# Two stages of a vision state-space kernel: statistics before weights, and time steps loaded first

## The chip, the cores and the metric

The kernel runs on one core of a Trainium2 chip. Five engines work side by side on their own instruction streams: TensorE (PE, matrix products; PEld are its weight loads), VectorE (DVE), ScalarE (ACT), GpSimd (POOL) and SyncE (SP, which here only issues transfers). They meet only through semaphores. Data moves between the chip's large memory and the on-chip memory by DMA. The metric is the device time of one execution in microseconds; a kernel's time is the median over its runs.

## What is computed

Two residual blocks follow each other on an image tensor of 4 x 64 x 64 x 96, each on a group-normalised input (32 groups of 3 channels, statistics over the whole image). The change touches the second block, which is computed by the fourth and the fifth stage (and finished by a sixth):

```python
x = x + first_block(_gn(x), ...)          # stages a, b, c
u = _gn(x)                                # mean and variance of each group and image
zxbcdt = u @ W_in                         # 96 -> 518 channels
z, xBCdt = zxbcdt[..., :192], zxbcdt[..., 192:]
xb = silu(depthwise_conv3x3(xBCdt, conv_w) + conv_b)      # 326 channels
dirs = [xb, transposed xb, and both reversed]             # four scan directions
dt = softplus(dts + dt_bias);  A = -exp(A_logs)
y = _ssd(xs, dt, A, Bs, Cs, 128) + xs * Ds                # state-space scan in chunks
out = sum of the four directions, back in image order
g = out * silu(z);  g = g * rsqrt(mean(g * g) + 1e-5) * norm_w
x = x + g @ W_out
```

## The kernel before

The program is six stages, written as blocks with every wait set by hand; nothing reorders it. At the end of a stage all engines meet, so each stage begins with idle engines and its own loads. The order in which an engine's program is written is the order in which it runs.

**The fourth stage, `stage_d`.** For each of the 4 images it normalises the input, multiplies by `W_in` and convolves, 16 blocks of 1,024 pixels in all (`n` = 0 to 15, four per image). Input product and 3x3 convolution are one matrix product: the kernel that fuses both (`wide`, made from `win` and `convk`) is transformed for pairs of neighbouring columns, and each float32 operand is cut in a high and a low part, so that one output group is 9 matmuls. A block has three channel tiles, `TILES`, of 128, 128 and 70 channels (`m` = 0, 1, 2; 4 groups of 9 matmuls each, in the order `ORDER`), and two gate tiles (`m` = 3, 4, weights `zide`). Before the first matmul stand two chains of set-up work. One makes the weights: five loads on SP (`ident`, `gavg`, `win`, `convk`, `bias`, semaphore `w_in`), then on DVE for each tile a product (L1448), `pair_weights` (L122 to L128) and `cut_in_two` (L98 to L101), with `fused_ready` raised by each tile and by the gates; scratch space is in `raw` and `bits`. The other makes the first image's input: SP loads `x1` (1.5 MB, L1244), DVE takes statistics (`gather` L1460, `fold` L1464, `spread`, `floor`, `invert` to L1481) with two small group averages on PE by `gavg` and a root on ACT; ACT scales the image into `xn` (L1368); POOL forms column differences in `raw` (`pair_inputs`, L139 to L142, for block 0, then on for later blocks as buffers come free); DVE cuts them (`lower_bits` L1488, `lower` L1495), ACT copies the upper part (`upper` L1375); PE starts (L1309). On DVE all weights stand ahead of the statistics; PE, ACT, DVE and POOL each wait for all five loads or for all weights.

From then on DVE adds up PE's four groups of each tile: `both` (L1507, L1508) after the second group, `one` (L1517) after the third and the fourth. PE may write a group of the next tile only when DVE (or ACT, for the first) has taken the same PSUM bank's group of this tile.

**The fifth stage, `stage_e`.** Four passes (`bo`: two image pairs by two scan orders). A pass begins with a prologue on the time steps `dtr` (loaded by `raw_times`, L1721, in pieces of 24 bytes): softplus on DVE and ACT, cumulative sums on PE by masks in `consts`, exponentials. Then 63 state steps: POOL weighs tokens (`weigh`, L1803) that SP loads into three slots `t1` (`load1`, L1739, 4 transfers per two steps), PE multiplies them (`states`, L1862), DVE carries the state (`decay` L2065, `gain` L2074). PE can run up to four steps ahead of DVE, which is how many PSUM banks it has for them, and POOL three ahead of PE. A slot is loaded again when PE has used it. Then 64 output steps follow. `lef` and `rig` are six pairs of operand tiles for those, whose fixed part is cast from `places` on DVE (L2001, L2002); a transfer (`places_in`) later writes their moving part. SP's program in the first pass: `consts`, `places`, three small tables, `dtr`, a wait for the 12 casts (`placed`), `load1` of three slots, `channels` (4 transfers of 1 MB, `bt` and `ct`), then on with `load1`.

Of the kernel before, what the change touches and what calls it, by code (L numbers as in the profile page):

```python
# [12 lines left out]
P = 128  # L13
B, H, W, C = 4, 64, 64, 96
# [1147 lines left out]
def stage_d(nc, io, scr):  # L1162

    TILES = [(0, P), (P, P), (2 * P, CONV - 2 * P)]
    with ExitStack() as ctx:
# [27 lines left out]
        convk = ev[0][0:C].rearrange("c m s -> c (m s)")[:, 0:9 * CONV].rearrange("c (k n) -> c k n", k=9)  # L1193

        def room(tile, rows, n):
            return tile.rearrange("c v r j -> c (v r j)")[:, 0:rows * n]

        w_in, x1_in, fused_ready, border, xn_ready = (sem(n) for n in ("w_in", "x1_in", "fused_ready", "border", "xn_ready"))
# [11 lines left out]
        LOADS = 5  # L1210
# [22 lines left out]
        with nc.Block() as block:  # L1233
            @block.sync
            def _(sp):
                for dst, src in ((ident[:], io["consts"][:, 0:P]), (gavg[:], io["gavg"]), (win[:], io["win2"]),
                                 (convk, io["convk2"].rearrange("(a t) c -> a t c", a=1).broadcast_to([C, 9, CONV])),
                                 (bias[:], io["conv_b2"])):
                    sp.dma_start(dst, src).then_inc(w_in, 16)
# [13 lines left out]
                load(0)  # L1253
                for n, m in WORK:
# [19 lines left out]
            def _(pe):  # L1274
                pe.wait_ge(w_in, 16 * LOADS)
# [9 lines left out]
                def turn(n, q):  # L1285
                    k = TURNS * n + q
                    pe.wait_ge(activated, 5 * (n + 1))
# [44 lines left out]
                pe.wait_ge(fused_ready, 4)  # L1332
# [22 lines left out]
            def _(act):  # L1355
                act.wait_ge(w_in, 16 * LOADS)
# [34 lines left out]
                def silu(n, m):  # L1391
                    act.wait_ge(summed, summed_by(n, m, 3 if m < 3 else 1))
# [46 lines left out]
            def _(dve):  # L1439
                own = Plain(setup)  # L1440
                dve.wait_ge(w_in, 16 * LOADS)
                for m, (c0, cn) in enumerate(TILES):
                    if m:
                        dve.wait_ge(fused_ready, m)
                    fused = room(raw[0][:], 9, cn).rearrange("c (k n) -> c k n", k=9)
# [915 lines left out]
```

## Time and profile before

| | us |
|---|---|
| median of 3 runs | 3223.07 (3222.32 to 3228.9) |
| profiled execution, its own time | 3229.43 |
| span of its trace | 3227.6 |
| fourth stage, in the trace | 1317.4 to about 1938.9 |
| fifth stage, in the trace | from 1938.9 |

The profile is one execution. Its time is 1.83 us more than its span (what lies around the program), and 6.4 us above the median of the runs. Times below are microseconds from the start of the span. In a row of the order of time, the first number is the start, the second the length, `xN` how many instructions are merged, and the bracket at the end says how long the engine had been idle before and what ended that.

### The profile page before, as it was taken

Reading aid. Unit: us, or ns where it says so; the run is one execution under the profiler, and the core shown is the slowest. Engines: PE = TensorE matmul, PEld = TensorE weight load, DVE = VectorE, ACT = ScalarE, POOL = GpSimd, SP = SyncE. Lnnn points to the kernel's source line nnn. Section 1 sums busy time; section 2 is a strip of 40 time slices with the busy share of each in tenths; the row PEclk is TensorE's granted clock in tenths of the full one; section 3 lists DMA queues with packets and bytes.
Section 4 is the critical chain, followed back from the end, with each engine's and each line's share of the span. In section 5 each row is a group of like instructions: output and inputs, shape, how many; then the busy total and the mean of one; then the engine's idle time right before and its main releaser. Section 6 shows DMA issues by size and latency. Waiting matters only on the chain. (4 is left out here: it accounts for less than half of the span.)

```text
span 3227.6 us, 51156 instructions
## 1 busy us (share of the span) xinstructions
PE 2722.6 (84%) x17792; PEld 1670.5 (52%) x17792; DVE 2328.2 (72%) x3457; ACT 1122.2 (35%) x1902; POOL 714.2 (22%) x908
## 2 busy tenths in 40 slices
PE   5999958999999799289999984797699589669787
PEld 3555533444444333067677762454466355446587
DVE  5555559999999778645555546897877789777655
ACT  3444334333443043234344331133033123203376
POOL 3220200000000000111021103685522468542100
PEclk9999979999999899689999997898899799889878
DMA  3323231111110277313232228644745754554499
GB/s 90 100 88 104 71 99 46 40 42 50 40 33 20 61 192 211 89 40 99 66 106 66 96 93 198 147 108 113 192 94 123 190 132 108 143 151 101 120 309 266
DMA packets 378937, 357.92 MB, mean 111 GB/s; under 512 B 118744, under 2 KB 308144, under 8 KB 378096
## 3 DMA queue, kind: packets, MB, share of 16 engines
q1 hardware_dynamic: 319312, 318.14, 37.0%
q10 hardware_dynamic: 59392, 36.74, 3.9%
q8 instruction: 138, 2.26, 0.3%
q14 instruction: 95, 0.78, 0.1%
HBM read 218.15 MB, written 136.58 MB: 110 GB/s over the span
## 5 line engine op out<-in xcount | busy, mean ns | idle before, releaser
L718 PE MATMUL b_V<-b_hp,b_diag 128*128 128x512 f32 x1280 | 564.6, 598 | 14.6 <-ACT b_hp L793 14.6
L1309 PE MATMUL d_m<-d_cut,d_wide 96*128 96x512 f32 (+1 forms) x1728 | 448.4, 410 | 18.2 <-DVE d_cut L1495 18.2
L1961 ACT ACTIVATE e_Pm<-e_eps 128x384 f32<-128x384 f32 x512 | 223.3, 488 | 605.4 <-PE e_eps L1873 561.3
L718 PEld LDWEIGHTS b_V<-b_hp,b_diag 128*128 128x128 f32 x1280 | 242.7, 190 | 312.2 <-issue 292.7
L1309 PEld LDWEIGHTS d_m<-d_cut,d_wide 96*128 96x128 f32 (+1 forms) x1728 | 298.6, 178 | 112.1 <-issue 18.2
L887 DVE SCALAR_TENSOR_TENSOR b_acc<-b_hp,b_wv,b_acc 128x1024 f32<-128x1024 f32 x256 | 328.2, 1282 | 7.6
L275 PE MATMUL a_m<-a_cut,a_wide 96*96 96x512 f32 x1152 | 282.7, 398 | 16.1 <-DVE a_cut L463 16.1
L1803 POOL TENSOR_TENSOR e_xw<-e_t,e_wst 128x384 f32<-128x384 f32 x252 | 231.8, 941 | 268.6 <-DMA e_t<-scr_tm 177.6
L275 PEld LDWEIGHTS a_m<-a_cut,a_wide 96*96 96x96 f32 x1152 | 184.9, 163 | 105.4 <-issue 20.8
L2082 DVE TENSOR_TENSOR e_Wm<-e_Pm 128x384 f32<-128x384 f32 x256 | 169.7, 663 | 83.8 <-PE e_yps L1903 62.0
L1891 PE MATMUL e_inps<-e_H,e_ct 64*64 64x384 f32 x1024 | 223.7, 514 | 1.4 <-DVE e_H L2074 1.4
L1903 PE MATMUL e_yps<-e_t,e_Wm 64*64 64x32 f32 x6144 | 216.9, 217 | 3.7 <-DVE e_acc L2102 3.7
L1903 PEld LDWEIGHTS e_yps<-e_t,e_Wm 64*64 64x64 f32 x6144 | 208.6, 137 | 5.3 <-DVE e_Wm L2088 4.0
L1430 POOL MEMSET d_xn<- 96x4356 f32 x1 | 3.7, 3725 | 868.2 <-POOLq L2285 868.2
L1862 PE MATMUL e_yps<-e_xw,e_t 64*64 64x192 f32 x992 | 125.6, 389 | 82.9 <-issue 82.4
L2065 DVE TENSOR_TENSOR e_tmp<-e_H,e_cd 128x384 f32<-128x384 f32 x252 | 181.9, 722 | 10.7 <-ACT e_cd L1981 2.7
L1862 PE MATMUL e_inps<-e_xw,e_t 64*64 64x192 f32 x1024 | 125.7, 380 | 49.3 <-issue 48.8
L1873 PE MATMUL e_eps<-e_rig,e_lef 128*128 128x384 f32 x512 | 157.6, 389 | 4.6 <-ACT e_Pm L1961 3.5
L1873 PEld LDWEIGHTS e_eps<-e_rig,e_lef 128*128 128x128 f32 x512 | 76.6, 189 | 152.6 <-issue 144.7
L2088 DVE TENSOR_TENSOR e_Wm<-e_Wm,e_cbps 128x384 f32<-128x384 f32 x256 | 141.8, 554 | 8.9
L1862 PEld LDWEIGHTS e_yps<-e_xw,e_t 64*64 64x64 f32 x992 | 82.1, 158 | 120.5 <-DMA e_t<-scr_tm 75.8
L2095 DVE TENSOR_TENSOR e_I<-e_inps,e_ein 128x384 f32<-128x384 f32 x256 | 140.8, 550 | 0.4 <-PE e_inps L1891 0.4
(245 smaller groups left out, 4408.3 us busy)
## 6 DMA issues: line engine op xcount, KB each, us to landing
e_t<-scr_tm SPq DMA_DIRECT2D x512, 128.0 KB, 3.0
scr_tm<-d_tok SPq DMA_DIRECT2D x32, 1036.0 KB, 4.5
e_t<-scr_tm SPq DMA_DIRECT2D x512, 48.0 KB, 2.4
scr_ys<-e_acc ACTq DMA_DIRECT2D x512, 48.0 KB, 2.3
f_y<-scr_ys SPq DMA_DIRECT2D x64, 384.0 KB, 5.3
scr_xs<-a_y SPq DMA_DIRECT2D x32, 384.0 KB, 3.0
scr_zs<-a_z SPq DMA_DIRECT2D x32, 384.0 KB, 3.5
b_xs<-scr_xs SPq DMA_DIRECT2D x48, 256.0 KB, 4.5
```

What stands on the lines that cost most here:

```text
L275: last = pe.matmul(m_ps[v][0:HALF, :], wide[e][:, dy, v, h * HALF:(h + 1) * HALF], cut[f][n % 2][:, v, dy:dy + BROWS, :], start=(dy == 0 a ...
L718: last = pe.matmul(V[i % 2][:, q * BLK:(q + 1) * BLK], diag[:, g, m, :], window(k, col, c * CROWS + q * ROWS, ROWS), start=(m == 0), stop= ...
L887: chain.up(dve.scalar_tensor_tensor(acc[i % 2][:], v, w, acc[i % 2][:], MUL, ADD))
L1309: last = pe.matmul(m_ps[v][0:cn, :], wide[e][:, dy, v, c0:c0 + cn], cut[f][n % 2][:, v, dy:dy + BROWS, :], start=(dy == 0 and (e, f) == CU ...
L1803: pool.tensor_tensor(xw[n % 3][:], t1[m % SLOTS][:, sources(r), 0:X].rearrange("p d (h c) -> p d h c", h=NH), both(wst[:, :, r:r + 1, :]), ...
L1862: last = pe.matmul(s_ps[r % 4][HALVES[e], d * DI:(d + 1) * DI], t1[m % SLOTS][HALVES[e], sources(r), X:X + NS][:, d], xw[n % 3][HALVES[e], ...
L1873: last = pe.matmul(e_ps[d][:, 0:NH * W], lef[z][:, u, :], rig[z][:, u, d * NH * W:(d + 1) * NH * W], start=True, stop=True)
L1891: last = pe.matmul(in_ps[k % 2][HALVES[e], 0:2 * DI], chan(ct, bo % 2, i, e), H[HALVES[e], i].rearrange("p d c -> p (d c)"), start=True, s ...
L1903: last = pe.matmul(y_ps[k % 2][HALVES[e], h * HD:(h + 1) * HD], Wm[n % 2][HALVES[e], h, :], t2[n % RING][HALVES[e], h * HD:(h + 1) * HD], ...
L1961: last = act.activation(Pm[n % 2][:, d, :], e_ps[d][:, 0:NH * W], ACT.Exp)
L2065: dve.tensor_tensor(tmp[r % 2][:].rearrange("p d (h c) -> p d h c", h=NH), ends(r).rearrange("p d (h c) -> p d h c", h=NH), cd[:, r].unsqu ...
L2082: dve.tensor_tensor(Wm[n % 2][:].rearrange("p h t -> p (h t)"), Pm[n % 2][:, 0], Pm[n % 2][:, 1], ADD).then_inc(w_step, 1)
```

## The change

In the fourth stage SP loads `gavg` and the first image ahead of the weights, `ident` last. On DVE the statistics come first; the kernels of tile 0 are made after them, those of tile 1 after the first block has been cut, those of tile 2 and of the gates after the first block's tile 0 has been added up. PE, ACT and POOL wait for what they need in place of everything: PE for `gavg`, then in block 0 for the kernels of each tile at that tile. Scratch space moves from `raw` and `bits` to the evacuation buffers `ev`, so that POOL may form its differences while weights are made. In the fifth stage SP loads the three small tables and the time steps first, then `consts` and `places`; SP's wait for the casts moves to just ahead of the first `places_in`; the casts move from ahead of the prologue to state steps 4 to 9, one pair each. No instruction is added or dropped.

```diff
@@ stage_d
-        convk = ev[0][0:C].rearrange("c m s -> c (m s)")[:, 0:9 * CONV]...
+        convk = ev[0][0:C].rearrange("c m s -> c (m s)")[:, 2 * BIG:2 * BIG + 9 * CONV]...
+        bench = ev[1][0:C].rearrange("c m s -> c (m s)")
...
-        LOADS = 5
+        LOADS = 4
...
             def _(sp):
-                for dst, src in ((ident[:], ...), (gavg[:], ...), (win[:], ...), (convk, ...), (bias[:], ...)):
-                    sp.dma_start(dst, src).then_inc(w_in, 16)
+                sp.dma_start(gavg[:], io["gavg"]).then_inc(groups_in, 16)
...
                 load(0)
+                for dst, src in ((win[:], ...), (convk, ...), (bias[:], ...), (ident[:], ...)):
+                    sp.dma_start(dst, src).then_inc(w_in, 16)
...
             def _(pe):
-                pe.wait_ge(w_in, 16 * LOADS)
+                pe.wait_ge(groups_in, 16)
...
                 def product(n, m, k):
+                    if n == 0 and k == 0:
+                        pe.wait_ge(fused_ready, m + 1)
...
                 def gate(n, m, k):
+                    if n == 0 and k == 0:
+                        pe.wait_ge(fused_ready, 4)
...
-                pe.wait_ge(fused_ready, 4)
...
             def _(act):
-                act.wait_ge(w_in, 16 * LOADS)
...
                 def silu(n, m):
+                    if n == 0 and m == 0:
+                        act.wait_ge(w_in, 16 * LOADS)
...
             def _(pool):
                 pool.memset(xn[:], 0.0).then_inc(border, 1)
-                pool.wait_ge(fused_ready, 4)
...
             def _(dve):
-                dve.wait_ge(w_in, 16 * LOADS)
-                for m, (c0, cn) in enumerate(TILES):
+                def kernels(m):
...
                 invert(0)
+                kernels(0)
                 for i in range(2):
                     lower_bits(0, i)
                 for i in range(2):
                     lower(0, i)
+                kernels(1)
                 for n, m in WORK:
+                    if (n, m) == (0, 1):
+                        kernels(2)
+                        gate_kernels()
@@ stage_e
             def _(sp):
-                sp.dma_start(consts[:]...).then_inc(w_in, 16)
-                sp.dma_start(places[:], io["places"]).then_inc(w_in, 16)
                 for dst, name in ((bias, "dt_bias"), (rate, "A_logs"), (skip, "D2")):
-                    sp.dma_start(...).then_inc(w_in, 16)
+                    sp.dma_start(...).then_inc(rates_in, 16)
...
                 raw_times(0)
-                sp.wait_ge(placed, 12)
+                sp.dma_start(consts[:]...).then_inc(w_in, 16)
+                sp.dma_start(places[:], io["places"]).then_inc(places_come, 16)
...
                         if g == 18:
+                            sp.wait_ge(placed, 12)
                             places_in(bo, 0)
...
             def _(pe):
-                pe.wait_ge(w_in, 16 * 5)
-                pe.wait_ge(placed, 12)
+                pe.wait_ge(w_in, 16)
...
                     for m in range(2):
                         pe.wait_ge(bc_in[m], 32 * (pr + 1))
+                    pe.wait_ge(placed, 12)
                     decay_args(bo, 0)
...
             def _(dve):
-                for k in range(3):
-                    for u in range(2):
-                        dve.tensor_copy(lef[k][:, u, :], places[:, 0:P]).then_inc(placed, 1)
-                        dve.tensor_copy(rig[k][:, u, :], places[:, P:]).then_inc(placed, 1)
...
+                        if bo == 0 and 4 <= r < 10:
+                            place(r - 4)
```

How the orders move. First SP's queue at the head of the fourth stage; `d_x` is the image, `d_ev` holds `convk`. Before:

```order
L1239 DMA d_ident<-in_consts 128x128
L1239 DMA d_gavg<-in_gavg 96x96
L1239 DMA d_win<-in_win 96x518
L1239 DMA d_ev<-in_convk 96x2934
L1239 DMA d_bias<-in_conv_b 128x3
L1244 DMA d_x<-scr_x 96x8x512 x2
```

Now:

```order
L1238 DMA d_gavg<-in_gavg 96x96
L1243 DMA d_x<-scr_x 96x8x512
L1256 DMA d_win<-in_win 96x518
L1256 DMA d_ev<-in_convk 96x2934
L1256 DMA d_bias<-in_conv_b 128x3
L1256 DMA d_ident<-in_consts 128x128
```

The image has moved from sixth to second place. Next DVE at the head of the fourth stage; the statistics end in `d_small`, `d_cut` are the first block's cut inputs, `d_t` its first sums. Before:

```order
L1448 TENSOR_TENSOR d_raw<-d_ev,d_win 96x630
...
L101 TENSOR_TENSOR d_zide<-d_win,d_bits 96x192
L1460 BN_STATS d_stats<-d_x 96x6 x8
L1464 BN_AGGR d_mv<-d_stats 96x2
...
L1481 SCALAR_TENSOR_TENSOR d_small<-d_zp,d_small 96x1
L1488 TENSOR_SCALAR d_bits<-d_raw 96x1152 x2
L1495 TENSOR_TENSOR d_cut<-d_raw,d_bits 96x1152 x2
L1507 TENSOR_TENSOR d_t<-d_c,d_m 128x512
```

Now:

```order
L1472 BN_STATS d_stats<-d_x 96x6 x8
...
L1493 SCALAR_TENSOR_TENSOR d_small<-d_zp,d_small 96x1
L1459 TENSOR_TENSOR d_ev<-d_ev,d_win 96x1152
...
L101 TENSOR_TENSOR d_wide<-d_ev 96x12x128
L1500 TENSOR_SCALAR d_bits<-d_raw 96x1152 x2
L1507 TENSOR_TENSOR d_cut<-d_raw,d_bits 96x1152 x2
L1459 TENSOR_TENSOR d_ev<-d_ev,d_win 96x1152
...
L1519 TENSOR_TENSOR d_t<-d_c,d_m 128x512
```

One tile's kernels stand between statistics and cuts, one behind the cuts, the rest (not shown) behind the first block's tile 0. Last, DVE in the first pass of the fifth stage; `e_tmp` is `decay`, `e_H<-e_tmp` is `gain`. Before:

```order
L2001 CAST e_lef<-e_places 128x128
L2002 CAST e_rig<-e_places 128x768
L2004 TENSOR_SCALAR e_rate<-e_rate 128x24
L2006 TENSOR_TENSOR e_skips<-e_skip 128x12
L2008 TENSOR_TENSOR e_skips<-e_skips 128x6
L2019 TENSOR_TENSOR e_H<-e_dtr,e_bias 128x768
```

Now:

```order
L2084 TENSOR_TENSOR e_tmp<-e_H,e_cd 128x384
L2093 TENSOR_TENSOR e_H<-e_tmp,e_inps 128x2x192
L2075 CAST e_lef<-e_places 128x128
L2076 CAST e_rig<-e_places 128x768
L2084 TENSOR_TENSOR e_tmp<-e_H,e_cd 128x384
L2093 TENSOR_TENSOR e_H<-e_tmp,e_inps 128x2x192
```

The casts have left the head of the stage and stand between state steps.

## Rows read from the trace of the kernel before

**Rows 1.** The page's busy time of each engine, and its share of the span.
```profile
PE 2722.6 (84%) x17792; PEld 1670.5 (52%) x17792; DVE 2328.2 (72%) x3457; ACT 1122.2 (35%) x1902; POOL 714.2 (22%) x908
```

**Rows 2.** Busy time by stretch: from the fourth stage's start to its first product.
```profile
core 0: us, PE busy (x) PEld busy (x) DVE busy (x) ACT busy (x) POOL busy (x), PEclk, DMA share, GB/s
1317.40:1372.89 55.49, 0.93 (x4) 0.82 (x5) 34.78 (x52) 8.71 (x5) 14.83 (x9) 0.50 0.37 82
```

**Rows 3.** Order of time, fourth stage's head: weights, statistics, first differences.
```profile
1326.26 1.35 DVE L1448 TENSOR_TENSOR d_raw<-d_ev,d_win 96x1152 f32<-96x1152 f32 x1 [12.45 <-DMA d_bias<-in_conv_b]
...
1334.06 1.35 DVE L1448 TENSOR_TENSOR d_raw<-d_ev,d_win 96x1152 f32<-96x1152 f32 x1
...
1341.86 0.81 DVE L1448 TENSOR_TENSOR d_raw<-d_ev,d_win 96x630 f32<-96x630 f32 x1
...
1347.84 4.84 DVE L1460 BATCH_NORM_STATS2 d_stats<-d_x 96x6 f32<-96x512 f32 x8
...
1355.38 0.15 DVE L1481 SCALAR_TENSOR_TENSOR d_small<-d_zp,d_small 96x1 f32<-96x1 f32 x1
...
1360.43 1.16 POOL L139 TENSOR_TENSOR d_raw<-d_xn 96x576 f32<-96x576 f32 x1 [39.29 <-ACT d_xn L1368]
```

**Rows 4.** Transfers of that stretch: issues, KB each, us from issue to landing.
```profile
d_x<-scr_x SPq DMA_DIRECT2D x1, 1536.0 KB, 13.3
```

**Rows 5.** The tile view of `d_x`: all four images' loads, issue to landing.
```profile
DMA to landing us min/median/max: 9.3/10.2/13.3
```

**Rows 6.** Order of time of SP's queue at the fourth stage's head.
```profile
1317.83 0.42 SPq L1239 DMA_DIRECT2D d_gavg<-in_gavg  x1
...
1319.70 0.43 SPq L1244 DMA_DIRECT2D d_x<-scr_x  x1
```

**Rows 7.** Order of time, fourth stage, first block: cuts, products, sums.
```profile
1364.96 3.33 DVE L1488 TENSOR_SCALAR d_bits<-d_raw 96x1152 int32<-96x1152 int32 x2 [9.43 <-POOL d_raw L142]
...
1368.22 4.53 DVE L1495 TENSOR_TENSOR d_cut<-d_raw,d_bits 96x1152 fp32r<-96x1152 f32 x2
...
1369.26 2.27 POOL L142 TENSOR_TENSOR d_raw<-d_xn 96x576 f32<-96x576 f32 x1
...
1372.89 27.29 PE L1309 MATMUL d_m<-d_cut,d_wide 96*128 96x512 f32 x103 [18.17 <-DVE d_cut L1495]
...
1384.70 0.69 DVE L1517 TENSOR_TENSOR d_ev<-d_t,d_m 128x512 f32<-128x512 f32 x1 [1.38 <-PE d_m L1309]
...
1391.59 0.75 DVE L1488 TENSOR_SCALAR d_bits<-d_raw 96x1152 int32<-96x1152 int32 x1
...
1398.52 1.35 DVE L1495 TENSOR_TENSOR d_cut<-d_raw,d_bits 96x1152 fp32r<-96x1152 f32 x1
```

**Rows 8.** Order of time of PE around a wait in the fourth stage.
```profile
1403.96 2.26 PE L1309 MATMUL d_m<-d_cut,d_wide 96*128 96x512 f32 x9
1410.62 0.44 PE L1279 MATMUL d_zp<-d_mv,d_gavg 96*96 96x1 f32 x2 [4.40 <-DVE d_mv L1464]
1410.92 4.19 PE L1309 MATMUL d_m<-d_cut,d_wide 96*128 96x512 f32 x9
```

**Rows 9.** Order of time, fifth stage's head.
```profile
1939.78 0.42 SPq L1713 DMA_DIRECT2D e_bias<-in_dt_bias  x1
...
1941.19 4.22 SPq L1721 DMA_DIRECT2D e_dtr<-scr_tm  x2
...
1945.16 0.23 DVE L2001 CAST e_lef<-e_places 128x128 fp32r<-128x128 f32 x1 [11.90 <-DMA e_skip<-in_D]
...
1948.90 7.74 SPq L1739 DMA_DIRECT2D e_t<-scr_tm  x12
...
1950.22 0.96 DVE L2019 TENSOR_TENSOR e_H<-e_dtr,e_bias 128x768 f32<-128x768 f32 x1 [0.86 <-DMA e_dtr<-scr_tm]
...
1982.30 1.63 POOL L1803 TENSOR_TENSOR e_xw<-e_t,e_wst 128x384 f32<-128x384 f32 x2 [10.21 <-DMA e_t<-scr_tm]
```

**Rows 10.** Order of time of DVE, state step 26 of the first pass.
```profile
2021.59 0.56 DVE L2074 TENSOR_TENSOR e_H<-e_tmp,e_yps 128x384 f32<-128x384 f32 x1 [6.41 <-PE e_yps L1862]
```

More of the change, by code:

```diff
@@ L1192, in stage_d, with room @@
         gate_ps = {3: zp_ps, 4: [turn_ps, turnz_ps]}
-        convk = ev[0][0:C].rearrange("c m s -> c (m s)")[:, 0:9 * CONV].rearrange("c (k n) -> c k n", k=9)
-        def room(tile, rows, n):
-            return tile.rearrange("c v r j -> c (v r j)")[:, 0:rows * n]
+        convk = ev[0][0:C].rearrange("c m s -> c (m s)")[:, 2 * BIG:2 * BIG + 9 * CONV].rearrange("c (k n) -> c k n", k=9)
+        bench = ev[1][0:C].rearrange("c m s -> c (m s)")
+        def room(rows, at, n):
+            return bench[:, at * P:at * P + rows * n]
+        groups_in = sem("groups_in")
         w_in, x1_in, fused_ready, border, xn_ready = (sem(n) for n in ("w_in", "x1_in", "fused_ready", "border", "xn_ready"))
@@ L1253, in _ @@
                 load(0)
+                for dst, src in ((win[:], io["win2"]),
+                                 (convk, io["convk2"].rearrange("(a t) c -> a t c", a=1).broadcast_to([C, 9, CONV])),
+                                 (bias[:], io["conv_b2"]), (ident[:], io["consts"][:, 0:P])):
+                    sp.dma_start(dst, src).then_inc(w_in, 16)
                 for n, m in WORK:
@@ L1286, in turn @@
                     k = TURNS * n + q
+                    if k == 0:
+                        pe.wait_ge(w_in, 16 * LOADS)
                     pe.wait_ge(activated, 5 * (n + 1))
@@ L1440, in _ @@
                 own = Plain(setup)
-                dve.wait_ge(w_in, 16 * LOADS)
-                for m, (c0, cn) in enumerate(TILES):
-                    if m:
+                def kernels(m):
+                    c0, cn = TILES[m]
+                    if m == 0:
+                        dve.wait_ge(w_in, 16 * LOADS)
+                    else:
                         dve.wait_ge(fused_ready, m)
-                    fused = room(raw[0][:], 9, cn).rearrange("c (k n) -> c k n", k=9)
-                    gw, gbits = (room(x[:], 12, cn).rearrange("c (y v n) -> c y v n", y=3, v=4) for x in (raw[1], bits))
+                    fused = room(9, 0, cn).rearrange("c (k n) -> c k n", k=9)
+                    gw, gbits = (room(12, at, cn).rearrange("c (y v n) -> c y v n", y=3, v=4) for at in (9, 21))
                     halfw, midw = (x[0:C].rearrange("c q s -> c (q s)")[:, 0:3 * cn].rearrange("c (y n) -> c y n", y=3) for x in tok)
@@ L1451, in _, with gate_kernels @@
                     cut_in_two(dve, own, gw, gbits, [w[:, :, :, c0:c0 + cn] for w in wide]).then_inc(fused_ready, 1)
-                dve.wait_ge(fused_ready, 3)
-                own.up(dve.tensor_scalar(win[:, 0:DI], win[:, 0:DI], 0.5, None, MUL))
-                own.settle(dve)
-                cut_in_two(dve, own, win[:, 0:DI], room(bits[:], 1, DI), [w[:] for w in zide]).then_inc(fused_ready, 1)
-                dve.wait_ge(fused_ready, 4)
+                def gate_kernels():
+                    dve.wait_ge(fused_ready, 3)
+                    own.up(dve.tensor_scalar(win[:, 0:DI], win[:, 0:DI], 0.5, None, MUL))
+                    own.settle(dve)
+                    cut_in_two(dve, own, win[:, 0:DI], room(2, 0, HALF), [w[:] for w in zide]).then_inc(fused_ready, 1)
                 def gather(b, i):
@@ L1929, in _ @@
             def _(act):
-                act.wait_ge(w_in, 16 * 5)
+                act.wait_ge(rates_in, 16 * 3)
                 act.preload_act_table_set(LOG_EXPS)
@@ L1997, in _ @@
             def _(dve):
[L1998 to L2002 removed]
+                dve.wait_ge(rates_in, 16 * 3)
                 dve.wait_ge(rates, 1)
@@ L2056, in prologue, with place @@
                     return later
+                def place(n):
+                    k, u = n // 2, n % 2
+                    dve.wait_ge(places_come, 16)
+                    dve.tensor_copy(lef[k][:, u, :], places[:, 0:P]).then_inc(placed, 1)
+                    dve.tensor_copy(rig[k][:, u, :], places[:, P:]).then_inc(placed, 1)
                 def decay(bo, r):
```

10 lines of the change are left out of this document (3 added, 7 removed).

## Prediction, made before the changed kernel ran

> **What bounds the kernel now.** The page first: PE is busy 84% of the span, far ahead of DVE's 72% [rows 1], but that is an average over six stages, and the change touches two stage heads, so I read those. The busy time by stretch shows the fourth stage's head: for 55.49 us PE works 0.93 us, while DVE works 34.78 and POOL 14.83 [rows 2]. What the reader is to see in the order of time there is one chain without overlap. DVE waits for the loads, makes all weights from 1326.26 to 1347.84, takes statistics until 1355.38 plus 0.15, ACT scales, POOL's differences for the first block run from 1360.43 [rows 3], DVE cuts them from 1364.96, and PE starts at 1372.89 [rows 7]. Behind that PE is the engine that runs nearly without gaps, so whatever PE's start gains, the stage's end gains, unless PE then stops for weights.
>
> In the fifth stage's head the chain is again on DVE: casts from 1945.16, then a wait of 0.86 us for the time steps, the prologue from 1950.22, and later POOL waits 10.21 us for tokens, until 1982.30 [rows 9].
>
> **The image arrives earlier.** Before, the image's load is issued sixth, at 1319.70 [rows 6], and takes 13.3 us [rows 4]: landed at 1333.0, and then it lies unused until 1347.84 [rows 3]. Now it is second in the queue, where `gavg` was, at 1317.83 [rows 6]. How long it takes there is shown by no row of its own; the nearest are the four loads of this tile, 9.3 at least and 13.3 at most [rows 5]. The 13.3 had `convk` ahead of it in the queue, 96 x 2934 numbers or 1.1 MB, and now only the 36 KB of `gavg` are; so I take 9.3, that is 1327.1, and keep 1331.1 (13.3) for the range. The weights now come last, but the bytes are the same in all: the whole set should land when the last one landed before, at about 1333.0.
>
> **Weights leave the path.** From the start of the statistics to PE's start it was 1372.89 - 1347.84 = 25.05 us [rows 3, 7]. Begun at 1327.1, the same chain gives PE a start at 1352.15, a gain of 20.7 us. What is put into it is one tile's kernels, 1334.06 - 1326.26 = 7.8 us [rows 3], and their cover is the time in which ACT scales and POOL differs: DVE is free 7.69 us after the statistics begin (1355.53 against 1347.84), at 1334.8, when the weights have been there for 1.8 us, and its kernels would end at 1342.6. POOL works from 12.59 us after the start, 1339.7 (1360.43 - 1347.84), for 4.5 us (1360.43 to 1364.96), to 1344.2. So alone they are hidden by 1.6 us.
>
> They are not alone: from 1339.7 on 2.9 us of DVE's kernels meet POOL's 4.5 us. How the two get on is in rows 7. Two bit cuts took 3.33 us together beside POOL, where one takes 0.75 by itself; two subtractions 4.53 us, where one takes 1.35; and a POOL difference 2.27 against 1.16 [rows 3, 7]. There 4.2 us of DVE's own work and 4.5 of POOL's filled the 7.9 us from 1364.96 to 1372.75: nine tenths of the sum, nearly one after the other. So 2.9 + 4.5 = 7.4 us become 0.9 x 7.4 = 6.7, up to 1346.4, where 1344.2 stood: a cost of 2.2 us, between 0 (no meeting) and 2.9 (strictly in turn). PE then starts at 1354.4. **Gain 18.4 us** (20.7 less 2.2, rounded down), from 13.8 (late image, strictly in turn) to 20.7.
>
> A rule of the Trainium skill speaks against just this placing. "SBUF — State Buffer", section "SBUF: two separate sides", says that DVE and GpSimd share one pair of ports as an exclusive lock, so that whichever starts second waits for the whole instruction of the other. By that rule the cost here would be the full 2.9 us and the total 0.7 us less than mine; the trace nearly agrees (7.9 us for 8.7 us of work).
>
> **The rest of the weights, while PE works.** PE needs tile 1's kernels when tile 0's four groups are done, 11.8 us after its start (1384.70 - 1372.89 [rows 7]). DVE makes them right behind the cuts, 7.8 us, but POOL's differences for block 2 begin then too: 0.9 x (7.8 + 4.5) = 11.1 us. That is on time by 0.7 us only, and the sums of tile 0 (`both`) that are queued behind these kernels come at 11.1 in place of 7.7; PE wants their bank for tile 1's second group, at 11.8 + 2.26 [rows 8] = 14.1, and they are done at 12.5. Then `one` twice, to about 13.9, and the kernels of tile 2 and of the gates, 1347.84 - 1341.86 = 6.0 us [rows 3], to 19.9; the tile's part of them ends near 18.8. PE comes to tile 2 at 11.8 + 4 x 2.26 = 20.8, and to tile 1's banks again at 23.1. `both` of tile 1 is queued behind all that and ends at 21.3. So three hand-overs fit, with 0.7 to 2 us of slack; I cost them at nothing. If cover is gone, a stop of a microsecond or two each is the price, and more if PE's clock falls: after a wait of 4.40 us the next nine matmuls took 4.19 us, where nine take 2.26 [rows 8].
>
> **The fifth stage.** Three issues now stand ahead of `dtr` where five stood: an issue is 0.47 us (three of them from 1939.78 to 1941.19 [rows 9]), so 0.94 us. The prologue starts when `dtr` lands, and the wait of 0.86 us behind the casts shows that they were hidden by it. So 0.9 us is gained there and no more. The larger move is SP's: with the wait for casts gone, the token loads start behind `dtr` (4.22 us from 1940.25) and two issues, at 1945.4 instead of 1948.90 [rows 9], 3.5 us earlier, and the 4 MB of `channels` behind them too. The tokens that POOL awaits at 1982.30 are queued behind those 4 MB; if the queue is what they wait for, they come 3.5 us earlier. From there loads, POOL and PE go hand in hand, so the shift stays. The casts, 3.7 us of DVE (1945.16 to 1948.90), now sit in the state chain at steps 4 to 9. PE may run four steps ahead of DVE and SP follows PE, so a delay of DVE by 3.7 us (some two to three steps) does not stop the loads, and DVE has caught up at step 26, where it waited 6.41 us [rows 10]. If that cover were gone it would cost up to 3.7 us. **Gain 3.0 us**, from -2.8 (0.9 less 3.7) to 3.5; I take the value near the upper end because the 10.21 us wait is a wait for a transfer.
>
> **The sum.** 18.4 + 3.0 = 21.4 us. The profiled execution took 3229.43, so it would be 3208.0; it lies 6.4 above the median of its kernel, and I carry the difference, not the level: 3223.07 - 21.4 = 3201.7, say 3202.
>
> **Rivals.**
> (a) *The image does not come earlier*, because the transfers share the queue and finish together. Then it lands at about 1333.0 as before; PE's chain starts there and 25.05 + 2.2 us later is 1360.3, gain 12.6, with the fifth stage 15.6: 3207.5. For it: no row shows this load without another in front. Against: the image landed 13.3 us after issue with the weights in front, and 9.3 is seen elsewhere.
> (b) *PE stops for weights at tiles 1 and 2.* Slack is 0.7 us at the first. Two stops of about 3 us, each followed by nine slow matmuls (4.19 - 2.26 = 1.9 us [rows 8]), cost 2 x 4.9 = 9.8: gain 11.6, 3211.5. For it: DVE is slowed twofold by POOL wherever they meet. Against: only 4.5 us of POOL's work fall there.
> (c) *Slower.* If every vector instruction of the weights ran at the pace of the bit cuts beside POOL, 3.33 / 1.5 = 2.2 times, their 21.6 us would take 47.5, 26 more on PE's path, and three hand-overs add three slow restarts of 1.9: 31.7 - 21.4 = 10 us slower, 3233. It decides from a pace of about 1.7 on. Against: it wants POOL busy all along, and POOL has two blocks of 4.5 us to do there.
> (d) *The fifth stage gives nothing*, the casts costing what the earlier loads bring: gain 18.4, 3204.7. This lies inside my own range.
>
> **How the numbers follow.** Chances: the forecast with (d) 0.76, (a) 0.12, (b) 0.08, (c) 0.04. The forecast's own bounds are 13.8 - 2.8 = 11.0 and 20.7 + 3.5 = 24.2, that is 3198.9 to 3212.1; the runs of before differ by 6.6 us, so the median may shift by some 3 us on either side. 3195 to 3211 holds (a) and most of the forecast, and leaves out (b), (c) and the tails. A measurement of this kernel can tell about 0.2%, 6.4 us, from no change. (c) is slower: 0.04; a gain under 6.4 us needs (b) and a bad fifth stage: 0.05; faster 0.91.
>
> **What would show it.** In the changed kernel's trace: the image's load landing near 1327 and the statistics starting there; the first tile's kernels between 1334.8 and about 1345, slow at their end; PE's first product near 1354.4; no PE wait over 1 us for DVE between the first block's tiles; the fourth stage ending 18 us earlier; `dtr` used 0.9 us earlier after the fifth stage's start, and POOL's tokens of step 6 some 3.5 us earlier. The prediction is wrong if the image lands after 1331, if PE shows gaps with half-clock matmuls in block 0, or if the state steps end later after the stage's start than they did.

## The result, and the profile after

| | before | after |
|---|---|---|
| median of 16 runs each, us | 3230.36 | 3212.70 |
| ratio, with its 95% interval | | 0.9943 (0.9926 to 0.9960) |
| fourth stage, in the trace | 621.5 | 603.2 |
| fourth stage, start to the first product | 55.5 | 37.6 |
| fifth stage, start to prologue | 11.3 | 9.3 |
| fifth stage, start to the last output of its first pass | 280.7 | 278.9 |

The change is faster, by some 0.6%. The ratio, times 3230, is a gain of 18.4 us (12.9 to 23.9). The medians are taken over all 16 runs; 3 of before and 4 of after, among them the profiled execution of after (3306.39 us, span 3304.6, with a stretch at half TensorE clock in a pass that the change does not touch), lie some 20 us or more above the rest, the ratio leaves them out, and without them the medians are 3226.75 and 3210.97, a gain of 15.8 us where it is 17.7 with them. From the trace of after I therefore take lengths inside the two stage heads and the first pass, not its total. A stage starts with its first instruction: the fourth at 1318.06 now (1317.41 before), the fifth at 1921.22 (1938.89).

The order of time of the fourth stage's head, after (SP's issue of the image, DVE and POOL, then PE's first block; start, length, what ended the idle time), answers to [rows 3, 6, 7]:

```profile
1318.45 0.42 SPq L1243 DMA_DIRECT2D d_x<-scr_x  x1
...
1328.42 4.84 DVE L1472 BATCH_NORM_STATS2 d_stats<-d_x 96x6 f32<-96x512 f32 x8 [13.96 <-DMA d_x<-scr_x]
...
1336.04 1.34 DVE L1459 TENSOR_TENSOR d_ev<-d_ev,d_win 96x1152 f32<-96x1152 f32 x1
...
1340.94 1.21 POOL L139 TENSOR_TENSOR d_raw<-d_xn 96x576 f32<-96x576 f32 x1 [19.15 <-ACT d_xn L1375]
...
1341.16 1.80 DVE L100 CAST d_wide<-d_ev 96x1536 fp32r<-96x1536 f32 x1
1342.88 2.71 DVE L101 TENSOR_TENSOR d_wide<-d_ev 96x1536 fp32r<-96x1536 f32 x1
1343.94 2.66 POOL L141 TENSOR_TENSOR d_raw<-d_xn 96x576 f32<-96x576 f32 x1
1347.75 3.33 DVE L1500 TENSOR_SCALAR d_bits<-d_raw 96x1152 int32<-96x1152 int32 x2 [2.16 <-POOL d_raw L142]
1351.01 4.53 DVE L1507 TENSOR_TENSOR d_cut<-d_raw,d_bits 96x1152 fp32r<-96x1152 f32 x2
1355.64 27.49 PE L1316 MATMUL d_m<-d_cut,d_wide 96*128 96x512 f32 x108 [20.34 <-DVE d_cut L1507]
```

DVE no longer makes weights first: it waits 13.96 us for the image and takes statistics at once, 10.4 us after the stage's start where it was 30.4. Tile 0's kernels (from 1336.04) end at 1345.59, before POOL's differences end at 1347.72, so they are covered; the price is seen in the cast and the subtraction beside POOL, 1.80 and 2.71 us, and in POOL's 2.66. The 108 products of the first block run as one group; PE's weight loads stand still once in it, for 0.49 us, at tile 1 (shown below).

The image's transfer in the transfers view of that stretch, after (issues, KB each, us from issue to landing), answers to [rows 4]:

```profile
d_x<-scr_x SPq DMA_DIRECT2D x1, 1536.0 KB, 9.9
...
d_ev<-in_convk SPq DMA_DIRECT2D x1, 1100.2 KB, 14.2
```

The image lands in 9.9 us where it took 13.3; `convk` now waits behind it, 14.2 us where it took 7.1.

The order of time at the fifth stage's head, after (SP, DVE, POOL), answers to [rows 9]:

```profile
1921.22 0.35 SPq L1728 DMA_DIRECT2D e_bias<-in_dt_bias  x1
...
1922.56 3.49 SPq L1736 DMA_DIRECT2D e_dtr<-scr_tm  x2
1926.09 2.50 SPq L1778 DMA_DIRECT2D e_consts<-in_consts  x1
...
1929.12 7.75 SPq L1754 DMA_DIRECT2D e_t<-scr_tm  x12
1930.51 0.96 DVE L2032 TENSOR_TENSOR e_H<-e_dtr,e_bias 128x768 f32<-128x768 f32 x1 [3.00 <-DMA e_dtr<-scr_tm]
...
1963.28 3.85 POOL L1820 TENSOR_TENSOR e_xw<-e_t,e_wst 128x384 f32<-128x384 f32 x4 [10.89 <-DMA e_t<-scr_tm]
```

The prologue starts 9.3 us after the stage's start (1930.51 - 1921.22) where it was 11.3, the token loads 7.9 where it was 10.0. But the issue of `consts` takes 2.50 us, and POOL still waits 10.89 us for tokens; it resumes 42.1 us after the stage's start, 43.4 before.

The page's busy time, after, beside [rows 1]:

```profile
PE 2825.1 (85%) x17792; PEld 1717.7 (52%) x17792; DVE 2336.4 (71%) x3457; ACT 1123.6 (34%) x1902; POOL 720.1 (22%) x908
```

The counts of instructions are those of before. PE is busy 102 us longer (2825.1 less 2722.6), and 98 of these lie in the second pass of the fifth stage, whose clock is shown in the last section.

### The profile page after: what moved, and what is told of

Same layout as the page of the kernel before. It is cut to its first block and busy times, and to the rows that moved or that the text cites. A ratio compares the mean times of both kernels' runs of the same rounds, so it can differ in the third digit from the quotient of the medians.

```text
span 3304.6 us, 51165 instructions
## 1 busy us (share of the span) xinstructions
PE 2825.1 (85%) x17792; PEld 1717.7 (52%) x17792; DVE 2336.4 (71%) x3457; ACT 1123.6 (34%) x1902; POOL 720.1 (22%) x908
## 5 line engine op out<-in xcount | busy, mean ns | idle before, releaser
L1907 PE MATMUL e_inps<-e_H,e_ct 64*64 64x384 f32 x1024 | 262.1, 594 | 2.7 <-DVE e_H L2093 2.7
L1919 PE MATMUL e_yps<-e_t,e_Wm 64*64 64x32 f32 x6144 | 253.0, 235 | 3.0 <-DVE e_acc L2121 3.0
L1919 PEld LDWEIGHTS e_yps<-e_t,e_Wm 64*64 64x64 f32 x6144 | 243.4, 157 | 5.1 <-DVE e_Wm L2107 3.2
L2084 DVE TENSOR_TENSOR e_tmp<-e_H,e_cd 128x384 f32<-128x384 f32 x252 | 182.1, 723 | 10.3 <-ACT e_cd L1998 2.5
L1889 PEld LDWEIGHTS e_eps<-e_rig,e_lef 128*128 128x128 f32 x512 | 88.8, 218 | 188.5 <-issue 177.5
L1889 PE MATMUL e_eps<-e_rig,e_lef 128*128 128x384 f32 x512 | 182.1, 441 | 2.2 <-DMA e_rig<-scr_rv 0.9
L1840 POOL TENSOR_TENSOR e_acc<-e_I 128x192 f32<-128x192 f32 x128 | 76.1, 595 | 332.9 <-DVE e_I L2114 332.9
```

The source lines that it names most:

```text
L1889: last = pe.matmul(e_ps[d][:, 0:NH * W], lef[z][:, u, :], rig[z][:, u, d * NH * W:(d + 1) * NH * W], start=True, stop=True)
L1907: last = pe.matmul(in_ps[k % 2][HALVES[e], 0:2 * DI], chan(ct, bo % 2, i, e), H[HALVES[e], i].rearrange("p d c -> p (d c)"), start=True, s ...
L1919: last = pe.matmul(y_ps[k % 2][HALVES[e], h * HD:(h + 1) * HD], Wm[n % 2][HALVES[e], h, :], t2[n % RING][HALVES[e], h * HD:(h + 1) * HD], ...
L2084: dve.tensor_tensor(tmp[r % 2][:].rearrange("p d (h c) -> p d h c", h=NH), ends(r).rearrange("p d (h c) -> p d h c", h=NH), cd[:, r].unsqu ...
```

## The experiments

Of each kernel's trace I read the same lengths (us): statistics after the fourth stage's start; first product after the statistics' start; the fourth stage; prologue after the fifth stage's start; the last output of its first pass after the same.

| kernel | statistics | to first product | fourth stage | prologue | first pass | time: ratio (95%), or us of one run |
|---|---|---|---|---|---|---|
| before | 30.4 | 25.05 | 621.5 | 11.3 | 280.7 | |
| before, once more | 30.5 | 25.0 | 622.4 | 10.9 | 279.5 | 3230.21 |
| after | 10.4 | 27.2 | 603.2 | 9.3 | 278.9 | 0.9943 (0.9926 to 0.9960) |
| after, once more | 10.2 | 27.2 | 603.6 | 9.1 | 277.9 | 3308.46 |
| fourth stage alone | 10.4 | 27.2 | 603.3 | 10.9 | 281.0 | 0.9945 (0.9926 to 0.9964) |
| fifth stage alone | 30.4 | 25.0 | 622.4 | 9.2 | 284.6 | 0.9999 (0.9981 to 1.0018) |
| fifth stage alone, once more | 30.3 | 25.0 | 622.0 | 9.2 | 278.0 | 3229.46 |
| casts in the prologue | 10.2 | 27.2 | 602.6 | 9.0 | 277.1 | 0.9937 (0.9918 to 0.9956) |
| image last | 15.3 | 27.2 | 607.4 | 9.3 | 278.6 | 3223.90 |
| weights in one block | 10.7 | 39.6 | 615.8 | 9.2 | 278.0 | 3322.31 |
| POOL held for block 1 | 10.6 | 23.4 | 601.8 | 9.0 | 284.3 | 0.9914 (0.9874 to 0.9954) |
| `ct` loaded late | 10.3 | 27.2 | 602.4 | 9.3 | 289.4 | 0.9981 (0.9940 to 1.0022) |
| POOL held for blocks 1, 2; casts in the prologue | 10.3 | 23.3 | 597.1 | 9.4 | 316.0 | 0.9946 (0.9927 to 0.9966) |
| POOL held for blocks 1, 2 | 10.3 | 23.4 | 598.9 | 9.5 | 279.4 | 0.9921 (0.9900 to 0.9941) |

The columns on the fourth stage repeat within about 1 us between kernels that share it; the first pass of the fifth stage does not (two executions of one kernel gave 284.6 and 278.0).

**Which stage carries it.** One kernel (`d_only`) has the fourth stage of the change and the fifth of before, the other (`e_only`) the reverse.

> The fourth stage of the changed kernel, all else as before. My theory (the gain is the fourth stage's: image 19.4 us earlier at the statistics, 2.2 us given back where the vector engine and GpSimd meet): fourth stage 603.2 us long as in the changed kernel's trace, against 621.5 before; total 18 us less, ratio 0.9943. Rival (the fifth stage's part is what counts, or part of the fourth stage's gain is lost later): total less than 12 us better.

> The fifth stage of the changed kernel, all else as before. My theory after the first comparison of traces: the prologue starts 2.0 us sooner after the stage's start (9.3 us in place of 11.3), and the state steps take 3 us longer from there (123 in place of 120) because the casts sit in the state chain: total within 2 us of before, ratio 0.9995 give or take 0.001. Rival (the prediction's term): 3.0 us less, ratio 0.9991; by total time the two can hardly be told apart, by the state steps in the trace they can: 120 less 2.6 there by the rival.

The fourth stage alone gives 0.9945, the whole change 0.9943; its stage is 603.3 us long. The fifth stage alone gives 0.9999. What is gained is the fourth stage's. The interval of the second ratio still reaches 6 us to either side, so by the total time a fifth stage worth 3 us is not excluded; by its trace the prologue came 2 us earlier, but its first pass ended 4 us later than before's.

**Was that late end the change's?** The same kernel again, beside before and after again.

> The fifth stage's part alone once more. In its first trace the prologue began 9.2 us after the stage's start, but the first pass ended at 284.6. If the 2 us of the earlier time steps normally last, the pass ends at 277 to 279 here, as in the executions of the whole change; if this part alone is slower, at 284 again.

> The kernel before once more, unaltered, for another trace of the fifth stage: prologue 11.3 us after the stage's start, last output of the first pass 280.7 to 281.0 us after it, as in the two traces that there are. If it lies two or more microseconds off, the fifth stage's 2 us are within the scatter of single executions.

> The changed kernel once more, unaltered, for a second trace. If the differences found in the first trace are the program's: fourth stage 603.2 us, prologue 9.3 us after the fifth stage's start, state steps 123.3 us. If they are scatter of one execution: state steps anywhere from 118 to 124.

This time the pass ended at 278.0, with the same early prologue. Over all kernels with the fifth stage of the change as it is, the pass ends at 284.6, 278.0, 278.9, 277.9, 278.6, 278.0, 284.3 and 279.4: a median of 278.8. With that of before it ends at 280.7, 279.5 and 281.0: 280.7. About 2 us, then, which is less than single executions scatter.

**Do the casts eat what the earlier loads bring?** They go back ahead of the state steps, three pairs into each of two waits of the prologue.

```diff
+                    if not bo:
+                        for c in range(3):
+                            place(c)
                     dve.wait_ge(t_ready, bo + 1)
...
                     dve.tensor_scalar(lndt[:], xb[:], 1e-38, None, MAX).then_inc(floor_ready, 1)
+                    if not bo:
+                        for c in range(3, 6):
+                            place(c)
...
-                        if bo == 0 and 4 <= r < 10:
-                            place(r - 4)
```

> The changed kernel with the six pairs of casts moved out of state steps 4 to 9 into two waits of the vector engine in the first pass's prologue: three pairs behind the first two instructions (it waits 1.95 us there), three ahead of the first decay weights (1.86 us). Theory (casts in the state chain take what the earlier loads bring): state steps 123.3 less about 3 = 120 us or below, total 3 us less than the changed kernel. Rival (the loads' queue sets the pace of the state steps whatever the vector engine does): state steps stay at 123, total as the changed kernel.

First two of the casts between state steps, in the order of time of DVE, after:

```profile
1960.91 0.22 DVE L2075 CAST e_lef<-e_places 128x128 fp32r<-128x128 f32 x1
1961.04 0.56 DVE L2076 CAST e_rig<-e_places 128x768 fp32r<-128x768 f32 x1
1961.51 0.55 DVE L2084 TENSOR_TENSOR e_tmp<-e_H,e_cd 128x384 f32<-128x384 f32 x1
```

Then POOL in the order of time of the kernel with the casts in the prologue:

```profile
1962.30 1.62 POOL L1820 TENSOR_TENSOR e_xw<-e_t,e_wst 128x384 f32<-128x384 f32 x2 [10.25 <-DMA e_t<-scr_tm]
```

The casts do cost DVE's chain something: its step 10 comes 49.8 us after the stage's start without them, 53.0 with them. But POOL still resumes at 41.4 us (1962.30 - 1920.92) after a wait of 10.25, and it starts its last state step, 62, at 133.8 us, where the two executions of the change have 135.0 and 134.3. So in these executions the casts cost about 1 us there at most, and by total time (0.9937 against 0.9943) nothing is seen of it: the theory that they eat the gain is not borne out. What runs on without a gap from about step 26 is SP, with a token transfer every 0.72 us (37.31 / 52); that SP sets the pace there is argued, not shown. This is the order of time of SP, after:

```profile
2016.41 37.31 SPq L1754 DMA_DIRECT2D e_t<-scr_tm  x52
```

**Are the tokens that POOL awaits queued behind `channels`?** `ct`, half of its 4 MB, is loaded later, among the token loads.

```diff
-                    for t, m in ((bt, 0), (ct, 1)):
-                        for e in range(2):
-                            sp.dma_start(t[HALVES[e], :], ...)
+                    for e in range(2):
+                        sp.dma_start(bt[HALVES[e], :], ...)
...
                         load1(bo, g)
+                        if o == 0 and g in (24, 28):
+                            channels_late(pr, (24, 28).index(g))
```

> The changed kernel with half of the 4 MB of channels (ct) loaded late in the state steps, behind the token loads of groups 24 and 28, in passes 1 and 3. Theory (the tokens of step 6 wait behind 4 MB in the queue): GpSimd's step 6 starts about 36 us after the fifth stage's start in place of 41 to 42, and step 12 is 2 to 4 us sooner; the pass ends 2 us sooner if the two late transfers hide beside the last steps. Rival (step 6 waits for its own credits, not for the queue): step 6 stays at 41. In either case the gain can be lost again by step 62, as the changed kernel's 2 us are, if the issue of transfers sets the pace from step 26 on.

POOL in the order of time of this kernel:

```profile
1952.55 0.96 POOL L1824 TENSOR_TENSOR e_xw<-e_t,e_wst 128x384 f32<-128x384 f32 x1 [2.42 <-DMA e_t<-scr_tm]
```

The wait falls from 10.89 to 2.42 us, and POOL resumes 33.7 us after the stage's start: the queue is what these tokens wait for, as the prediction said. But the pass ends at 289.4. POOL starts state step 50 at 121.9 and step 62 at 143.6, where before has 117.0 and 134.2: the late 2 MB cost more than the early tokens gave. The order of time of POOL shows where it waits for tokens again:

```profile
2040.80 1.63 POOL L1824 TENSOR_TENSOR e_xw<-e_t,e_wst 128x384 f32<-128x384 f32 x2 [7.97 <-DMA e_t<-scr_tm]
...
2057.51 1.62 POOL L1824 TENSOR_TENSOR e_xw<-e_t,e_wst 128x384 f32<-128x384 f32 x2 [6.18 <-DMA e_t<-scr_tm]
```

The two late loads of 1 MB, which take 7.9 us to land, were issued at 2028.99 and 2047.18, 10 to 12 us ahead of the end of such a wait; in SP's order the tokens that POOL wants now stand behind these loads.

**What is the image's place worth?** The load goes behind the weights; all else is the change.

```diff
-                load(0)
                 for dst, src in ((win[:], ...), (convk, ...), (bias[:], ...), (ident[:], ...)):
                     sp.dma_start(dst, src).then_inc(w_in, 16)
+                load(0)
```

> The changed kernel with one thing undone: in the fourth stage the image is loaded behind the weights again, as before. Theory (transfers of one queue land in the order of their issue): statistics begin 15.6 us after the stage's start in place of 10.2, the first product 5.4 us later at 42.8, the fourth stage 608.6 us long in place of 603.2. Rival (a) of the prediction (transfers share the queue and end together): statistics at 10.2 as in the changed kernel.

The transfers view of this kernel, then DVE in its order of time:

```profile
d_x<-scr_x SPq DMA_DIRECT2D x1, 1536.0 KB, 13.0
```

```profile
1332.80 4.84 DVE L1472 BATCH_NORM_STATS2 d_stats<-d_x 96x6 f32<-96x512 f32 x8 [18.88 <-DMA d_x<-scr_x]
```

The image lands 13.0 us after its issue and the statistics start 15.3 us into the stage, 4.9 later; the first product is 4.9 later too, and the stage 4.3 us longer. This kernel has the times that rival (a) described, and they are not those of the change.

**What is making the kernels tile by tile worth?** All of them go ahead of the first block's cuts.

```diff
                 kernels(0)
+                kernels(1)
+                kernels(2)
+                gate_kernels()
                 for i in range(2):
                     lower_bits(0, i)
...
-                kernels(1)
                 for n, m in WORK:
-                    if (n, m) == (0, 1):
-                        kernels(2)
-                        gate_kernels()
```

> The changed kernel with all weights of the fourth stage made in one block between the statistics and the first block's cuts, not tile by tile. Theory (what pays is that weights lie beside other work): the vector engine is free 18.0 us after the stage's start, makes 21.6 us of weights beside 9.0 us of GpSimd's work (0.9 of the sum, 27.5), cuts for 4.2 us: first product 49.7 us after the start in place of 37.4, the fourth stage about 615 us. Rival (only the image's place in the queue pays): 603 us as in the changed kernel.

DVE and PE in the order of time of this kernel, from the first instruction of the moved weights:

```profile
1343.86 2.19 DVE L1459 TENSOR_TENSOR d_ev<-d_ev,d_win 96x1152 f32<-96x1152 f32 x1
...
1362.20 1.42 DVE L1500 TENSOR_SCALAR d_bits<-d_raw 96x1152 int32<-96x1152 int32 x2
1363.54 2.62 DVE L1507 TENSOR_TENSOR d_cut<-d_raw,d_bits 96x1152 fp32r<-96x1152 f32 x2
1366.26 27.25 PE L1316 MATMUL d_m<-d_cut,d_wide 96*128 96x512 f32 x108 [32.73 <-DVE d_cut L1507]
```

The first product comes 50.3 us after the stage's start, 12.7 later than in the change, and the stage is 12.6 us longer. The moved weights take 18.3 us there (1362.20 - 1343.86). That only 12.7 are lost has two reasons in the rows: the wait of 2.16 us for POOL is filled, and the cuts run when POOL has finished, at 1.42 and 2.62 us in place of 3.33 and 4.53. That pointed to the next kernel.

**Is the meeting with POOL on the path?** POOL waits for tile 1's kernels before it forms block 1's differences, so that it is silent during block 0's cuts.

```diff
                     pool.wait_ge(xn_ready, n // NBIG + 1)
+                    if n == 1:
+                        pool.wait_ge(fused_ready, 2)
```

> The changed kernel with GpSimd held back: its differences for block 1 wait until the second tile's weights are made, so the first block's cuts run alone. Theory (the two engines hinder each other, and the hindrance is on the path): the four cut instructions take 4.2 us in place of 7.9, the first product comes 23.5 us after the statistics' start in place of 27.2, the fourth stage is 599.5 us long in place of 603.2, the total 3.7 us less. Rival (GpSimd has nothing to do with the slow cuts): 27.2 us and 603.2 us. A third way: the work held back meets the sums of block 0 and stops TensorE there: first product earlier, stage no shorter.

DVE, PE and POOL in the order of time of this kernel:

```profile
1347.22 1.43 DVE L1502 TENSOR_SCALAR d_bits<-d_raw 96x1152 int32<-96x1152 int32 x2 [2.16 <-POOL d_raw L142]
1348.57 2.62 DVE L1509 TENSOR_TENSOR d_cut<-d_raw,d_bits 96x1152 fp32r<-96x1152 f32 x2
1351.29 19.89 PE L1316 MATMUL d_m<-d_cut,d_wide 96*128 96x512 f32 x72 [16.51 <-DVE d_cut L1509]
...
1363.53 1.77 POOL L139 TENSOR_TENSOR d_raw<-d_xn 96x576 f32<-96x576 f32 x1
1364.30 1.16 DVE L122 COPY d_ev<-d_ev 96x210 f32<-96x210 f32 x1
...
1371.59 8.81 PE L1316 MATMUL d_m<-d_cut,d_wide 96*70 96x512 f32 x36 [0.41 <-DVE d_wide L101]
```

The cuts take 4.0 us (1351.19 less 1347.22) in place of 7.8, and PE starts 3.8 us earlier after the statistics. The stage is only 1.3 us shorter, the third way of the expectation. At 1363.53 POOL goes on to block 2, and now meets the kernels of tile 2: a copy of 210 columns takes 1.16 us, and PE waits 0.41 us for them at tile 2.

**Both meetings out of the way.** POOL is held for block 2 as well, until the gates' weights are made; once with the casts in the prologue, once with those of the change.

```diff
+                    if n in (1, 2):
+                        pool.wait_ge(fused_ready, 2 * n)
```

> The changed kernel with GpSimd held back twice (block 1's differences until the second tile's weights are made, block 2's until the gates' weights are made) and the casts in the waits of the prologue. Theory (what the first hold gave at the first product, 3.4 us, was partly lost because block 2's differences then met the third tile's weights and TensorE came late to its tile): fourth stage 599.9 us long in place of 603.2 and 601.8, total 23 us less than the kernel before, ratio 0.993. Rival (TensorE loses it at its slow clock however the weights come): 601.8 us again.

> The changed kernel with the two holds of GpSimd alone (the casts stay in state steps 4 to 9). The fourth stage took 597.1 us with both holds and the casts elsewhere, 6 less than the changed kernel's 603.2, but the total showed none of it. If the fourth stage's gain lasts: fourth stage 597 us, total 6 us less than the changed kernel, ratio to the kernel before 0.9925. If the total's scatter or something behind the fourth stage takes it: ratio 0.9945 again.

DVE and PE in the order of time of the second kernel:

```profile
1349.27 2.62 DVE L1509 TENSOR_TENSOR d_cut<-d_raw,d_bits 96x1152 fp32r<-96x1152 f32 x2
1351.99 28.36 PE L1316 MATMUL d_m<-d_cut,d_wide 96*128 96x512 f32 x108 [16.51 <-DVE d_cut L1509]
...
1365.14 0.30 DVE L122 COPY d_ev<-d_ev 96x210 f32<-96x210 f32 x1
```

The same copy takes 0.30 us, PE does not stop, and the fourth stage takes 597.1 and 598.9 us: 6.0 and 4.2 less than in the change. By total time the holds alone give 0.9921 (0.9900 to 0.9941), which beats before and lies below the change's 0.9943, but with overlapping intervals; with the casts moved as well it is 0.9946, and its profiled execution had a first pass that ended late, at 316.0: there PE waited 1.56 us for a transfer until 2141.58, and was granted half its clock from then on (0.50 from 2160 to 2200). That the holds make the whole kernel faster than the change is shown for the stage, not for the total.

## Why the prediction was right, and where it was wrong

The direction and the place held, and the gain within its interval: 21.4 us were forecast, 18.4 measured (12.9 to 23.9). The time did not: 3212.70 lies 10.7 us above 3202 and 1.7 above the range's upper end. It lies nearest to rival (b)'s 3211.5, whose stops were not there.

- **The step that failed is the level**: "I carry the difference, not the level: 3223.07 - 21.4", with "the median may shift by some 3 us on either side". The median of 16 runs of before is 7.3 us above the one of three on which I stood. Half of that, 3.7 us, is the luck of a sample of three that fell low among 13 runs between 3221.63 and 3234.37; the other 3.6 is what the three longest of the 16 add to the median. The profiled execution, 3229.43, was nearer the median that counted, and I had set its level aside. Beside the 7.3 us of level stand 3.7 of gain (21.4 against 17.7 by the medians); 0.3 of rounding goes off. The range was too narrow by the prediction's own terms: the forecast's own bounds reached 3212.1, the 3 us of shift that it allowed the median would have made that 3215, and the range stopped at 3211.
- **The image arrives earlier**: statistics at 1327.1 forecast, 1328.4 measured, of which 0.65 is the stage's later start. The load took 9.9 us, not 9.3. From the stage's start the statistics came 20.1 us earlier (30.43 - 10.36), where 20.7 were forecast. Rival (a) is refuted by that landing, and image last shows what it would have been: with the image behind the weights the first product was 13.0 us earlier than before's (55.5 - 42.5) where (a) had 12.6; the change has 17.9.
- **Weights leave the path**: 27.25 us from the statistics to PE's start forecast (25.05 + 2.2), 27.22 measured. The Trainium skill's lock between DVE and GpSimd ("SBUF — State Buffer", section "SBUF: two separate sides") would have made it 2.9 us in place of 2.2. The trace does not agree: the cost was 2.17 us, by the nine tenths that [rows 7] gave. The fourth stage came out 18.3 us shorter (621.5 - 603.2), 18.4 forecast; as its length repeats only within about 1 us, and the first product gained 17.9, an agreement to 0.1 is in part luck.
- **The rest of the weights, while PE works**: costed at nothing, and it cost next to nothing; tile 1's kernels took from 1355.46 to 1366.1, 10.7 us for the 11.1 forecast. But the slack of 0.7 us was not there: PE is done with tile 0 after some 10.4 us, not 11.8, which was the time when DVE took tile 0's last sum. In the order of time, the change shows its weight loads (PEld) waiting 0.49 us for these kernels; the kernel with the casts in the prologue, whose fourth stage is the change's, shows PE itself waiting 0.22 us. First the change, then that kernel:

```profile
1366.19 16.45 PEld L1316 LDWEIGHTS d_m<-d_cut,d_wide 96*128 96x128 f32 x72 [0.49 <-DVE d_wide L101]
```

```profile
1355.73 10.33 PE L1316 MATMUL d_m<-d_cut,d_wide 96*128 96x512 f32 x36 [20.34 <-DVE d_cut L1507]
1366.28 16.93 PE L1316 MATMUL d_m<-d_cut,d_wide 96*128 96x512 f32 x72 [0.22 <-DVE d_wide L101]
```

  So rival (b) has its stops, of 0.2 to 0.5 us, but not its two of 3 us. Rival (c), which wanted every weight slowed 2.2 times, is refuted by the start of the products and the length of the stage.
- **The fifth stage**: 3.0 us forecast; about 2 are seen at the end of the first pass, below what the totals tell, and not by the forecast's path. Two terms were mis-sized in opposite ways. The prologue gained 2.0 us, not 0.9: `dtr` was issued 1.0 us earlier, as forecast, and it was used 7.95 us after its issue (1930.51 - 1922.56) where it had been 9.03 (1950.22 - 1941.19 [rows 9]); in the change its queue has `consts` and `places` behind it, where it had them in front. The token loads gained 2.1 us, not 3.5: the step "at 1945.4", behind "two issues", priced these at 0.47 us each, and the first took 2.50 behind `dtr`. POOL resumed 1.3 us earlier, not 3.5. "so the shift stays" was wrong too: POOL starts its last state step no earlier, in its order of time, before and then after:

```profile
2073.09 0.83 POOL L1803 TENSOR_TENSOR e_xw<-e_t,e_wst 128x384 f32<-128x384 f32 x1 [1.70 <-DMA e_t<-scr_tm]
```

```profile
2056.21 0.83 POOL L1820 TENSOR_TENSOR e_xw<-e_t,e_wst 128x384 f32<-128x384 f32 x1 [0.53 <-DMA e_t<-scr_tm]
```

  That is 134.2 us after the stage's start before, in both executions, and 135.0 and 134.3 in the two of the change: the state steps end no earlier, if anything later, which the prediction had named as a sign against itself. The 2 us at the pass's end arise behind it, in the output steps (143.9 and 143.7 us from there to the last output, 146.5 and 145.3 before), and no run shows why. Rival (d) was near: no gain is left at the end of the state steps, but its reason (the casts) is not borne out.

## What to carry to other kernels

Where a stage begins with two chains of set-up on one engine, run first the chain that other engines continue, and put only so much of the other into it as its waits cover; here the product started 17.9 us earlier, of which undoing the loads' order took back 4.9 and undoing the split by tile 12.7. Where two engines slow each other, price the cover with both running, and try holding the one whose work is not yet wanted. And a forecast of a time needs the level of the kernel before, and three runs do not give it: carry the difference, and give the level a range as wide as the executions differ.

## What the runs showed of the hardware

**An issue behind a load of small pieces.** `dtr` comes in pieces of 24 bytes. Its two issues take 3.49 us, and the issue of `consts` behind them 2.50. Before, `consts` stood first in the order of time of SP:

```profile
1938.89 0.36 SPq L1710 DMA_DIRECT2D e_consts<-in_consts  x1
```

0.36 us there, and 2.46 to 2.85 in the other kernels with `dtr` first. The load is slow for its size as well, in the transfers view of 1920 to 1935, after:

```profile
e_dtr<-scr_tm SPq DMA_DIRECT2D x2, 96.0 KB, 6.4
```

96 KB in 6.4 us, where the image's 1,536 KB took 9.9. The Trainium skill ("DMA: Bandwidth & Descriptors", section "Specifications") puts the least size of a piece for full rate at 512 bytes, and the trace agrees as to the direction; what `dtr` would take in larger pieces was not tried.

**DVE beside POOL.** With POOL silent (held for block 1) two bit cuts take 1.43 us and two subtractions 2.62; with POOL at work (the change) 3.33 and 4.53. A copy of 210 columns goes from 0.30 (held for blocks 1, 2) to 1.16 (held for block 1 alone).

**A whole stretch at half clock.** The busy time by stretch in the second pass of the fifth stage, after (busy us of each engine, granted TensorE clock as a share of full speed):

```profile
2400.00:2425.00 25.00, 25.00 (x224) 14.93 (x222) 11.89 (x25) 5.32 (x13) 3.58 (x6) 0.50 0.26 62
...
2500.00:2525.00 25.00, 25.00 (x209) 14.31 (x206) 12.63 (x27) 5.24 (x12) 3.58 (x6) 0.50 0.24 60
```

PE is busy all of each stretch and is granted 0.50, that is 1.2 of its 2.4 GHz; the pass takes 378.7 us where before's took 277.0. The same pass was as long, 379.2, in the other profiled execution of the change. As in [rows 8], the slow products follow a wait of PE, here where the state steps end and the output steps begin (order of time of PE, after):

```profile
2326.78 1.55 PE L1907 MATMUL e_inps<-e_H,e_ct 64*64 64x384 f32 x4 [1.67 <-DVE e_H L2093]
```

The granted clock was 1.00 from 2320 to 2325 and 0.50 from 2330 to 2335, and it stayed there while PE was busy without a break. Four more profiled executions (after once more, weights in one block, `ct` loaded late, POOL held for blocks 1, 2) have the same wait of 1.67 us in this place and the same long stretch at 0.50 behind it. The wait alone does not decide: before once more and image last waited 1.68 and 1.81 us there, and were granted 1.00 again within 20 us. What keeps the clock down was not tested.
